# The reciprocal root of the MLP's variance: a power on GpSimd in place of a square root on ScalarE and a reciprocal on VectorE

## The chip, the cores and the metric

The kernel runs on all 8 cores of one Trainium2 chip. Every core runs the same program on its own images; there is no exchange between them. The metric is the device time of the slowest core in microseconds (us). A core has five engines that run their own instruction streams and meet through semaphores: TensorE (PE in the rows; PEld is its weight load), VectorE (DVE), ScalarE (ACT), GpSimd (POOL), and SyncE (SP), which issues the transfers. An instruction waits until its semaphores have reached their counts, and what stands behind it on the same engine waits with it.

## The reference, cut to what matters

Four blocks follow each other, each adding its result to x. The first two are Fourier attention layers whose last part is an MLP of two spectral convolutions. All norms are over the pixels of one image:

```python
def _inorm(x, g, b):
    m = jnp.mean(x, axis=(-2, -1), keepdims=True)
    v = jnp.var(x, axis=(-2, -1), keepdims=True)
    return (x - m) * jax.lax.rsqrt(v + EPS) * g + b

def _fno_layer(x, w, ws, bs, out_hw, norm_gb=None, act=False):
    skip = ...                                   # x times a scalar, plus a bias
    fno = _spec_conv(x, w, out_hw)               # FFT, 64 x 33 kept modes times w, inverse FFT
    if norm_gb is not None:
        fno = _inorm(fno, norm_gb[0], norm_gb[1])
    y = fno + skip
    return jax.nn.gelu(y, approximate=False) if act else y

m = _fno_layer(an, wM0, ..., (norm_g[3], norm_b[3]), act=True)
m = _fno_layer(m, wM1, ..., (norm_g[4], norm_b[4]), act=False)
output = _inorm(m, norm_g[5], norm_b[5]) + attention
```

So an MLP needs, for every image, three times the reciprocal root of a variance: after the first convolution, after the second, and of the sum at the end. The third block is an up- and down-sampling convolution, the fourth a spectral convolution; neither has such a norm.

## The kernel before, in words

A core holds 32 images of 128 x 128 pixels in SBUF, image rows on the 128 partitions. The two attention layers are a loop over L. The MLP of a layer is a software pipeline of 26 steps (`STEPS = NM + 10`) over 16 units (`NM`): a unit is four images, 8 units go through the first convolution and 8 through the second. The order on each engine is the order in which the code of its block is written; nothing is rearranged afterwards.

In step i, TensorE transforms unit i forward along one axis (L1046), makes the second transform of unit i-1 (L1059, L1060), the inverse of unit i-2 (L1071) and the last inverse of unit i-3 (L1080). ScalarE copies the results out of PSUM (L779, L780, L792, L807) and applies the Gelu to unit i-7 (L786), which is the input of the forward transform in step i+1. VectorE multiplies by the modes (L1409, L1410), GpSimd adds the two products (L662). VectorE takes statistics of what comes out (L395), applies the norm (L400) and adds the skip (L1391).

Norm factors are made for two units (8 images) at a time, in a round. `round_of(i)` says which steps have one: a "first" round for the norm inside a convolution, in steps 6, 8, ..., 20, and a "second" one for the norm at the end, in steps 17, 19, 21 and 23, twelve in all. Each works on 8 columns of [128, 8]:
- TensorE averages over partitions (`pe_mean`, L322), VectorE forms squares and deviations (`dve_var_in`, L339 to L342), TensorE averages again (`pe_var`, L328);
- ScalarE takes the square root of variance plus epsilon from PSUM into SBUF (`act_std`, L333), in the same step, ahead of that step's Gelu;
- VectorE takes the reciprocal (`dve_rstd`, L346) in the next step, and makes scale and shift from it (`affine`, L358 to L363; a second round adds L1384).

In steps 18 to 25 ScalarE applies the last scale and shift image by image (L800) and GpSimd adds the result to x (L669); after the last of these the next layer begins with a group norm on VectorE (L373), which needs all of x. The attention norms and the group norms take their roots with the same helper on ScalarE. In a step's code the place of `act_std` is this:

```python
if round_of(i - 1):
    act_std(act, 8, round_of(i - 1)[2])
if 0 <= i - 7 < NU:
    o = 512 * (i - 7)
    act.wait_ge(S["pre_gelu"], L * NU + i - 6)
    nc.scalar.activation(..., ACT.Gelu).then_inc(S["gelu_ready"], 1)
```

Of the kernel before, what the change touches and what calls it, by code (L numbers as in the profile page):

```python
# [18 lines left out]
EPS = 1e-5  # L19
# [110 lines left out]
def build(nc, io):  # L130
# [6 lines left out]
    with ctx:  # L137
        SB = 53200
        NLOW = 8216
# [56 lines left out]
        assert BI + 32 <= NLOW  # L196
# [77 lines left out]
        def par(L, col):  # L274
# [3 lines left out]
            stats_taken mean_ready var_in var_ready std_ready dve_order pool_order  # L278
# [16 lines left out]
        rounds = {"mean": 0, "var_in": 0, "var": 0, "std": 0, "rstd": 0}  # L295

        def nth(stage):

            rounds[stage] += 1
            return rounds[stage]  # L300
# [43 lines left out]
        def dve_rstd(dve, C, o=0):  # L344
            dve.wait_ge(S["std_ready"], nth("rstd"))
            link(nc.vector.reciprocal(sb[:, RS + o:RS + o + C], sb[:, RS + o:RS + o + C]), dve, "dve")  # L346

# [207 lines left out]
        def _(gp):  # L555
# [7 lines left out]

            gp.wait_ge(S["taps_loaded"], 16)
# [18 lines left out]
            for L in range(NL):  # L583
# [70 lines left out]
                for i in range(STEPS):  # L654
                    if 1 <= i <= NM:

                        k = L * NM + i - 1
                        b_ = k % 2
                        gp.wait_ge(S["gb_used"], k + 1)
                        if k >= 2:  # L660
                            gp.wait_ge(S["zc_psum"], k - 1)
                        nc.gpsimd.tensor_tensor(sb[:, SP + 264 * b_:SP + 264 * b_ + 264], sb[:, T1 + 264 * b_:T1 + 264 * b_ + 264],  # L662
                                                sb[:, T2 + 264 * b_:T2 + 264 * b_ + 264], add).then_inc(S["sp_ready"], 1)
                    if NU <= i - 10 < NM:
# [30 lines left out]
        def _(act):  # L695
# [3 lines left out]
            for L in range(NL):  # L699
# [70 lines left out]
                for i in range(STEPS):  # L770
# [10 lines left out]
                    if round_of(i - 1):  # L781
                        act_std(act, 8, round_of(i - 1)[2])
# [20 lines left out]
                    if 0 <= i - 3 < NM:  # L803
                        k = L * NM + i - 3
                        o = HH + 512 * ((i - 3) % NU)
                        act.wait_ge(S["h_psum"], k + 1)
                        nc.scalar.activation(sb[:, o:o + 512], bank[3][:, :], ACT.Copy).then_inc(S["h_ready"], 1)  # L807

# [403 lines left out]
        def _(dve):  # L1212
# [4 lines left out]

            v.memset(sb[:, EPSC:EPSC + 1], EPS).then_inc(S["sel_cast"], 1)
            dve.wait_ge(S["x_loaded"], 64)
            dve.wait_ge(S["consts_loaded"], 96)  # L1220
            for L in range(NL):
# [144 lines left out]
                for i in range(STEPS):  # L1366
# [4 lines left out]
                    if ready:  # L1371
                        kind, gg, place = ready
                        g = gg % (NU // 2)
                        dve_rstd(dve, 8, place)
# [25 lines left out]
                    if 0 <= i - 1 < NM:  # L1400
# [5 lines left out]
                        if k >= 2:  # L1406
# [4 lines left out]
                                        at(WI + 66 * j, [[0, 4], [33, 2], [1, 33]]), mult).then_inc(S["gb_used"], 1)  # L1411
                    if i < 3:
# [150 lines left out]
```

## Time and profile before

| | |
|---|---|
| median of 3 runs | 1155.66 us (1152.35 to 1156.15) |
| the profiled execution | 1152.81 us, span 1151.0 us on its slowest core (core 4) |
| spans of the 8 cores | 1141.8 to 1151.0 us |
| busy, share of the span | PE 70%, PEld 52%, DVE 61%, ACT 24%, POOL 28% |
| the chain that ended last, by engine | PE 53%, DVE 31%, SPq 4%, issue 4%, ACT 3% |
| ScalarE's table loads | 26, 1283 ns each |

Busy shares are averages over stages with different limits, so the table only says that no engine is the limit throughout. The chain goes back from the last instruction, at each step to what released it; ScalarE and GpSimd are hardly on it. "Issue" in it is time for which the profile shows no wait. All rows below are of core 4.

### The profile page before, as it was taken

How to read it: one execution, taken by the hardware profiler on the slowest of the kernel's cores; microseconds unless marked ns; L12 is line 12 of the kernel's file. 1: busy time of each engine (PE TensorE's matmuls, PEld its weight loads, DVE VectorE, ACT ScalarE, POOL GpSimd, SP SyncE). 2: the span in 40 equal slices, each digit the busy share in tenths (PEclk: the TensorE clock that was granted, in tenths of full speed). 3: DMA queues.
4: the chain of work that ended last, by engine and by line, in shares of the span. 5: the costliest groups of instructions: out<-in, count | busy, mean ns of one | idle time of the engine just before them, and what ended most of it. 6: DMA issues, size and time to landing. Idle time of an engine off the chain costs nothing.

```text
span 1151.0 us, 20211 instructions; the slowest of 8 cores (1141.8 to 1151.0 us)
## 1 busy us (share of the span) xinstructions
PE 809.7 (70%) x8188; PEld 597.9 (52%) x8188; DVE 704.5 (61%) x1732; ACT 276.0 (24%) x598; POOL 325.6 (28%) x438
## 2 busy tenths in 40 slices
PE   0156779998998205567999899721949999667746
PEld 0054365677997205436567799710324444347744
DVE  2867968858778687796885887867202112324332
ACT  0022001223475401200122347440101111052100
POOL 5952407850111296230784011131000000300000
PEclk9997678988899556777998889855979999878968
DMA  7028011120000001901110000005952210033781
GB/s 192 0 73 117 1 49 36 46 80 1 1 2 1 1 0 48 137 5 50 36 48 14 1 1 1 1 0 139 213 127 64 72 46 1 1 75 79 151 158 26
DMA packets 84522, 60.30 MB, mean 52 GB/s; under 512 B 49032, under 2 KB 69676, under 8 KB 84300
## 3 DMA queue, kind: packets, MB, share of 16 engines
q1 hardware_dynamic: 84429, 59.01, 23.4%
q8 instruction: 65, 1.06, 0.4%
q14 instruction: 28, 0.23, 0.1%
HBM read 47.17 MB, written 8.86 MB: 49 GB/s over the span
## 4 chain that ended last, share of the span: by engine, by line
PE 53%; DVE 31%; SPq 4%; issue 4%; ACT 3%; DMA 3%; POOL 0%; DVEq 0%; ACTq 0%
DVE columns L1267 8%; PE bank L1092 5%; PE bank L1001 5%; DVE columns L400 4%; PE bank L968 4%; PE bank L1110 4%; PE bank L1046 3%; DVE low_columns L395 3%; PE bank L1169 3%; PE bank L947 2%; PE bank L1060 2%; PE bank L1059 2%; PE bank L980 2%; PE bank L1187 2%; DVE low_columns L373 2%
## 5 line engine op out<-in xcount | busy, mean ns | idle before, releaser
L653 POOL TENSOR_TENSOR columns<-columns 128x128 f32<-128x128 f32 (+1 forms) x272 | 121.4, 448 | 84.3 <-DVE columns L1317 82.7
L1317 DVE TENSOR_TENSOR columns<-bank,columns 128x384 f32<-128x384 f32 (+1 forms) x272 | 126.6, 536 | 17.8 <-PE bank L968 17.5
L322 PE MATMUL bank<-low_columns 128*128 128x8 f32 (+2 forms) x136 | 26.8, 313 | 132.1 <-DVE low_columns L395 73.2
L1432 DVE SCALAR_TENSOR_TENSOR columns<-bank,columns 128x512 f32<-128x512 f32 x40 | 26.1, 688 | 142.6 <-ACT columns L818 142.6
L1092 PE MATMUL bank<-x_rows,up_mats 120*128 120x512 f32 x160 | 77.7, 629 | 34.1 <-DMA x_rows<-scratch_x 34.1
L1267 DVE TENSOR_TENSOR columns<-columns,bank 128x1024 f32<-128x1024 f32 x44 | 96.6, 2268 | 0.0
L322 PEld LDWEIGHTS bank<-low_columns 128*128 128x128 f32 x136 | 24.7, 257 | 135.5 <-DVE low_columns L395 76.3
L400 DVE TENSOR_SCALAR columns<-columns,low_columns 128x128 f32<-128x128 f32 x256 | 92.2, 433 | 0.8
L662 POOL TENSOR_TENSOR columns<-columns 128x264 f32<-128x264 f32 x32 | 24.5, 766 | 205.3 <-DVE columns L1410 183.9
L927 PE MATMUL bank<-columns 128*32 128x256 f32 x432 | 40.9, 532 | 43.8 <-DVE columns L1267 43.5
L1092 PEld LDWEIGHTS bank<-x_rows,up_mats 120*128 120x128 f32 x160 | 29.9, 197 | 76.4 <-issue 61.1
L968 PE MATMUL bank<-columns,low_columns 96*128 96x384 bf16 (+1 forms) x272 | 64.6, 336 | 7.0 <-DVE columns L1317 2.9
L690 POOL MEMSET columns<- 128x12544 f32 x1 | 10.6, 10552 | 204.3 <-DVE low_columns L1437 204.3
L395 DVE BATCH_NORM_STATS2 low_columns<-columns 128x6 f32<-128x128 f32 x320 | 67.5, 278 | 1.2
L1001 PE MATMUL bank<-columns 128*32 128x128 f32 (+1 forms) x1632 | 59.6, 281 | 0.4 <-POOL columns L653 0.3
L557 POOL TENSOR_TENSOR columns<-columns 128x576 f32<-128x576 f32 (+3 forms) x44 | 53.0, 1205 | 10.1 <-DMA columns<-in_vf 6.9
L1060 PE MATMUL bank<-low_columns,columns 128*128 128x66 f32 x256 | 51.3, 283 | 0.0
L927 PEld LDWEIGHTS bank<-columns 128*32 128x32 f32 x432 | 16.9, 153 | 65.7 <-issue 32.1
L1059 PE MATMUL bank<-low_columns,columns 128*128 128x66 f32 x256 | 50.8, 282 | 0.0
L1110 PE MATMUL bank<-columns 128*32 128x512 f32 x448 | 49.9, 594 | 0.0
L818 ACT ACTIVATE columns<-bank 128x512 f32<-128x512 f32 x40 | 22.1, 599 | 113.9 <-PE bank L1097 113.9
L1001 PEld LDWEIGHTS bank<-columns 128*32 128x32 f32 x1632 | 41.1, 112 | 13.9 <-ACT columns L752 9.2
(185 smaller groups left out, 1682.6 us busy)
## 6 DMA issues: line engine op xcount, KB each, us to landing
x_rows<-scratch_x SPq DMA_DIRECT2D x24, 418.8 KB
columns<-in_w3r SPq DMA_DIRECT2D x12, 520.0 KB, 11.0
columns<-in_w3i SPq DMA_DIRECT2D x12, 520.0 KB, 12.9
columns<-scratch_xb SPq DMA_DIRECT2D x32, 192.0 KB
scratch_xn<-columns SPq DMA_DIRECT2D x2, 2048.0 KB, 10.3
columns<-scratch_xn SPq DMA_DIRECT2D x8, 512.0 KB, 11.0
low_columns<-in_w3r SPq DMA_DIRECT2D x4, 520.0 KB, 11.6
low_columns<-in_w3i SPq DMA_DIRECT2D x4, 520.0 KB, 13.5
```

Source lines behind the costliest of these rows:

```text
L395: last = nc.vector.bn_stats(sb[:, st + 6 * j:st + 6 * j + 6], sb[:, src + n * 128:src + n * 128 + 128])
L400: last = nc.vector.tensor_scalar(sb[:, dst + n * 128:dst + n * 128 + 128], sb[:, src + n * 128:src + n * 128 + 128], sb[:, s_at + n - n0:s ...
L653: nc.gpsimd.tensor_tensor(form(1), form(0), form(1), add).then_inc(S["comb_ready"], 1)
L927: last = mm(bank[4][32 * r:32 * r + 32, 0:256], at(X2 + tf + j, [[NX2, 32]]), sb[:, o:o + 256], start=j + f == 0, stop=j == KJ - 1 and f = ...
L968: mm(bank[REP[r]][:, 0:3 * KY * nk], sb[0:96, SEL:SEL + 512].bitcast(bf16)[:, 128 * c:128 * c + 128], moving, start=True, stop=True).then_ ...
L1001: last = mm(bank[3 + 3 * (kk % 2)][32 * r:32 * r + 32, n * part:n * part + n], sb[:, at_ + 32 * c:at_ + 32 * c + 32], at(BX + 384 * (k % N ...
L1059: mm(dst, sb[:, o:o + 128], cst(C_FB1, 66), start=True, stop=False)
L1060: last = mm(dst, sb[:, o + 64:o + 192], cst(C_FB2, 66), start=False, stop=True)
L1092: mm(bank[k % 4][:, :], up_mats[0:3 * RX, 128 * shifts:128 * shifts + 128], at_part(x_rows, BLK * (k % (2 * NB)) + 3 * shifts, [[NP_, 4], ...
L1110: last = mm(bank[4][32 * block_:32 * block_ + RY, :], back(1 if block_ == 0 else 0, dq), at(o, [[NP_, 4], [1, W]]), start=dq == 0, stop=dq ...
L1267: last = v.tensor_tensor(at(ZZ + 3072 * (k % 2) + 1024 * f, [[32, 32], [1, 32]]), at(X2 + j + KJ * f, [[0, 32], [NX2, 32]]), pat(j // 5, 9 ...
L1317: v.tensor_tensor(sb[:, o:o + n], bank[(0, 1, 2, 7)[c % 4]][:, 0:n], sb[:, x:x + n], mult).then_inc(S["bx_ready"], 1)
```

## The change

The twelve rounds of an MLP get their reciprocal root in another way. VectorE adds epsilon to the variance and writes it from PSUM to SBUF (`dve_var_out`), in the step of the round, behind its products with the modes and ahead of the statistics of the first convolution. GpSimd raises that to the power -0.5 (`pool_rstd`), the exponent from a column of constants that is read for all 8 columns, behind its sum of products and ahead of its addition into x. VectorE waits for the result where it had the reciprocal, in the next step. ScalarE's root leaves the MLP loop. The other norms stay as they are.

```diff
+        POWER = BI + 32
...
+        def dve_var_out(dve, C, o=0):
+
+            dve.wait_ge(S["var_ready"], nth("rstd"))
+            nc.vector.tensor_scalar(sb[:, RS + o:RS + o + C], bank[7][:, VAR + o:VAR + o + C], EPS, None, add).then_inc(S["std_ready"], 1)
+
+        def pool_rstd(gp, C, n, o=0):
+
+            gp.wait_ge(S["std_ready"], n)
+            nc.gpsimd.tensor_tensor(sb[:, RS + o:RS + o + C], sb[:, RS + o:RS + o + C], at(POWER, [[0, C]]), ALU.pow).then_inc(S["rstd_ready"], 1)
...
         @block.gpsimd
...
+                    if round_of(i - 1):
+
+                        pool_rstd(gp, 8, 4 * (L + 1) + nth("pool"), round_of(i - 1)[2])
                     if NU <= i - 10 < NM:
...
         @block.scalar
...
-                    if round_of(i - 1):
-                        act_std(act, 8, round_of(i - 1)[2])
                     if 0 <= i - 7 < NU:
...
+                rounds["std"] += NM // 2 + NU // 2
...
         @block.vector
...
+            v.memset(sb[:, POWER:POWER + 1], -0.5).then_inc(S["power_ready"], 1)
...
                     if ready:
                         kind, gg, place = ready
                         g = gg % (NU // 2)
-                        dve_rstd(dve, 8, place)
+                        dve.wait_ge(S["rstd_ready"], nth("powered"))
...
+                    if round_of(i - 1):
+                        dve_var_out(dve, 8, round_of(i - 1)[2])
                     if i < 3:
```

The new lines shift the numbers: in the changed kernel's order below L779 has become L794, L780 L795, L786 L799, L792 L805, L807 L820, L1409 and L1410 L1424 and L1425, L395 L406, L400 L411, L1391 L1406.

ScalarE in step 8, the first Gelu step with a round, before (the L779 and L780 copies, the round, the Gelu, and two copies):

```order
L779 ACTIVATE columns<-bank 128x4x128 [waits gb_psum,ga_psum]
L780 ACTIVATE columns<-bank 128x4x64
L333 ACT_TABLE_LOAD
L333 ACTIVATE low_columns<-bank,low_columns 128x8 [waits var_ready]
L786 ACT_TABLE_LOAD
L786 ACTIVATE columns<-columns 128x512 [waits pre_gelu]
L792 ACTIVATE columns<-bank 66x512 [waits h_psum,zc_psum]
L807 ACTIVATE columns<-bank 128x512 [waits h_psum]
```

And the same place now:

```order
L794 ACTIVATE columns<-bank 128x4x128 [waits gb_psum,ga_psum]
L795 ACTIVATE columns<-bank 128x4x64
L799 ACTIVATE columns<-columns 128x512 [waits pre_gelu]
L805 ACTIVATE columns<-bank 66x512 [waits h_psum,zc_psum]
L820 ACTIVATE columns<-bank 128x512 [waits h_psum]
```

The root and both table loads are gone. The order has no further table load on ScalarE until the group norm that follows the loop, where one now stands ahead of the root.

VectorE at the end of step 8 and the start of step 9, before (products with the modes, statistics, reciprocal, factors):

```order
L1409 TENSOR_TENSOR columns<-bank,low_columns 128x264 [waits sp_ready,gb_psum]
L1410 TENSOR_TENSOR columns<-bank,low_columns 128x264
L395 BN_STATS low_columns<-columns 128x6 [waits h_ready]
L395 BN_STATS low_columns<-columns 128x6 x3
L346 RECIPROCAL low_columns<-low_columns 128x8 [waits std_ready]
L358 TENSOR_SCALAR low_columns<-low_columns 128x8 [waits dve_order]
L359 SCALAR_TENSOR_TENSOR low_columns<-low_columns 128x8 [waits dve_order]
```

And now:

```order
L1424 TENSOR_TENSOR columns<-bank,low_columns 128x264 [waits sp_ready,gb_psum]
L1425 TENSOR_TENSOR columns<-bank,low_columns 128x264
L352 TENSOR_SCALAR low_columns<-bank 128x8 [waits var_ready]
L406 BN_STATS low_columns<-columns 128x6 [waits h_ready]
L406 BN_STATS low_columns<-columns 128x6 x3
L369 TENSOR_SCALAR low_columns<-low_columns 128x8 [waits rstd_ready]
L370 SCALAR_TENSOR_TENSOR low_columns<-low_columns 128x8 [waits dve_order]
```

One small instruction has come ahead of the statistics (L352), one has gone behind them (the reciprocal), and the first factor waits for GpSimd instead of ScalarE.

VectorE at the end of step 21 and the start of step 22, now (norm and skip of a unit, its statistics, the added instruction, the factors of the next step):

```order
L1406 SCALAR_TENSOR_TENSOR columns<-columns,low_columns 128x512 [waits dve_order]
L406 BN_STATS low_columns<-columns 128x6 [waits dve_order]
L406 BN_STATS low_columns<-columns 128x6 x3
L352 TENSOR_SCALAR low_columns<-bank 128x8 [waits var_ready]
L369 TENSOR_SCALAR low_columns<-low_columns 128x8 [waits out_ready,rstd_ready]
L370 SCALAR_TENSOR_TENSOR low_columns<-low_columns 128x8 [waits dve_order]
```

Before, the reciprocal stood between the statistics and the factors here. Now the added instruction, whose result GpSimd needs, stands directly ahead of the instruction that needs GpSimd's.

## Rows read from the trace of the kernel before

**Rows 1.** The page's head.

```profile
span 1151.0 us, 20211 instructions; the slowest of 8 cores (1141.8 to 1151.0 us)
```

**Rows 2.** Stretches: length, busy us of PE, PEld, DVE, ACT, POOL, granted clock, DMA.

```profile
320.00:362.00 42.00, 40.03 (x354) 39.08 (x354) 33.78 (x128) 30.74 (x50) 6.00 (x8) 1.00 0.01 2
362.00:405.00 43.00, 15.11 (x82) 13.68 (x80) 30.59 (x133) 16.97 (x43) 11.19 (x11) 0.60 0.00 1
```

**Rows 3.** Chain of waits in step 8 and after: start us, us, what.

```profile
320.46 1.27 issue
321.74 0.64 ACT columns L786
322.42 1.16 PE bank L1046 x8
...
327.08 0.89 PE bank L1046 x8
```

**Rows 4.** Timeline of steps 8 to 10: start us, us, instruction [idle before <-releaser].

```profile
320.44 1.28 ACT L786 ACT_TABLE_LOAD   x1
...
321.17 0.75 POOL L662 TENSOR_TENSOR columns<-columns 128x264 f32<-128x264 f32 x1 [4.64 <-DVE columns L1410]
...
321.78 0.19 DVE L346 RECIPROCAL low_columns<-low_columns 128x8 f32<-128x8 f32 x1
...
322.42 1.16 PE L1046 MATMUL bank<-low_columns,columns 128*128 128x128 f32 x8 [0.48 <-ACT columns L786]
...
325.35 0.43 DVE L1409 TENSOR_TENSOR columns<-bank,low_columns 128x264 f32<-128x264 f32 x1 [0.65 <-PE bank L1060]
...
328.36 0.17 DVE L339 COPY low_columns<-bank 128x8 f32<-128x8 f32 x1 [1.46 <-PE bank L322]
...
332.85 1.16 PE L1046 MATMUL bank<-low_columns,columns 128*128 128x128 f32 x8 [0.48 <-ACT columns L786]
```

**Rows 5.** Table loads on ScalarE, grouped by line: xcount | busy us, mean ns | idle before.

```profile
L333 ACT ACT_TABLE_LOAD x13 | 16.7, 1283 | 8.8 <-PE bank L328 8.6
...
L786 ACT ACT_TABLE_LOAD x10 | 12.8, 1283 | 0.2
```

**Rows 6.** GpSimd's two-input additions, grouped by line and shape.

```profile
L653 POOL TENSOR_TENSOR columns<-columns 128x128 f32<-128x128 f32 x256 | 116.9, 457 | 82.3 <-DVE columns L1317 80.7
...
L662 POOL TENSOR_TENSOR columns<-columns 128x264 f32<-128x264 f32 x32 | 24.5, 766 | 205.3 <-DVE columns L1410 183.9 <-PE bank L1071 21.4
```

**Rows 7.** Timeline of steps 16 and 17.

```profile
359.07 0.17 DVE L339 COPY low_columns<-bank 128x8 f32<-128x8 f32 x1 [0.70 <-PE bank L322]
...
363.21 0.75 POOL L662 TENSOR_TENSOR columns<-columns 128x264 f32<-128x264 f32 x1 [4.79 <-DVE columns L1410]
...
364.63 0.23 DVE L358 TENSOR_SCALAR low_columns<-low_columns 128x8 f32<-128x8 f32 x1
```

**Rows 8.** Timeline of steps 21 to 25, the end of the loop.

```profile
387.13 0.17 DVE L339 COPY low_columns<-bank 128x8 f32<-128x8 f32 x1 [1.11 <-PE bank L322]
...
387.71 0.20 DVE L346 RECIPROCAL low_columns<-low_columns 128x8 f32<-128x8 f32 x1
...
391.47 0.18 DVE L346 RECIPROCAL low_columns<-low_columns 128x8 f32<-128x8 f32 x1
...
397.31 1.02 PE L328 MATMUL bank<-low_columns 128*128 128x8 f32 x4 [0.76 <-DVE low_columns L342]
...
398.53 4.71 ACT L800 ACTIVATE columns<-columns,low_columns 128x128 f32<-128x128 f32 x12
...
398.90 0.23 DVE L358 TENSOR_SCALAR low_columns<-low_columns 128x8 f32<-128x8 f32 x1
...
399.64 0.17 DVE L1384 TENSOR_TENSOR low_columns<-low_columns 128x8 f32<-128x8 f32 x1
```

**Rows 9.** Timeline of TensorE in step 6.

```profile
302.69 1.02 PE L322 MATMUL bank<-low_columns 128*128 128x8 f32 x4 [1.58 <-DVE low_columns L395]
```

**Rows 10.** The stretch behind it, columns as in rows 2.

```profile
303.00:308.00 5.00, 5.00 (x25) 5.00 (x25) 1.34 (x7) 0.00 (x0) 0.00 (x0) 0.50 0.01 3
```

More of the change, by code:

```diff
@@ L138, in build @@
         SB = 53200
-        NLOW = 8216
+        NLOW = 8224
         with nc.sbuf_tensor("low_columns", [128, NLOW], f32) as low_columns, nc.sbuf_tensor("columns", [128, SB - NLOW], f32) as columns:
@@ L195, in build @@
         BI = WI + 2 * 66
-        assert BI + 32 <= NLOW
+        POWER = BI + 32
+        assert POWER + 1 <= NLOW
         XA = NLOW
@@ L277, in build @@
         names = """x_loaded consts_loaded weights_loaded sel_cast
-            stats_taken mean_ready var_in var_ready std_ready dve_order pool_order
+            stats_taken mean_ready var_in var_ready std_ready power_ready rstd_ready dve_order pool_order
             gn_ready xn_ready a_form b_form hi_ready r1_ready mid_ready r2_ready lo_ready parts_moved a_psum
@@ L293, in build @@
         S = {n: ctx.enter_context(nc.semaphore(n)) for n in names}
-        rounds = {"mean": 0, "var_in": 0, "var": 0, "std": 0, "rstd": 0}
+        rounds = {"mean": 0, "var_in": 0, "var": 0, "std": 0, "rstd": 0, "pool": 0, "powered": 0}
         def nth(stage):
@@ L560, in ts @@
                 link(nc.gpsimd.tensor_scalar(o, a, s1, s2, o1, o2) if s2 is not None else nc.gpsimd.tensor_scalar(o, a, s1, None, o1), gp, "pool")
+            gp.wait_ge(S["power_ready"], 1)
             gp.wait_ge(S["taps_loaded"], 16)
```

## The prediction

> **What bounds the kernel now.** I read the page's first part first: over the span of 1151.0 us [rows 1] no engine is busy throughout, so what limits the kernel changes from stage to stage and has to be read inside the stage that is changed. That stage is the MLP loop of 26 steps, once a layer; I read it in the first layer. The table by stretches shows two regimes: in the Gelu steps TensorE is 95% busy (40.03 of 42 us) at the full granted clock, and in the last 43 us it works 15.11 us, at 0.60, while VectorE works 30.59 [rows 2]. The chain of waits in order of time, read third, says what ends last in the first regime. Once every two steps it leaves TensorE: after the variance matmul and ScalarE's square root come 1.27 us that the chain calls issue, then the Gelu (0.64), and only then TensorE's next forward transform [rows 3]. The timeline names the 1.27: Sqrt and Gelu need different tables, and ScalarE loads one before the root, under TensorE's work, and one after it, at 320.44, on the chain; TensorE stands 0.48 us ahead of the L1046 matmuls at 322.42 [rows 4]. Two steps (a pair) take 332.85 - 322.42 = 10.43 us, and a layer has four such pairs. The page counts the loads: ten at the Gelu's line, five a layer, and thirteen at L333, the root's helper, ten of them in the MLP loops [rows 5].
>
> **The change, part by part.** Removed are twelve roots on ScalarE a layer, with the five loads before roots and four of the five before Gelus, and twelve reciprocals on VectorE. No DMA and no TensorE instruction moves. Added are twelve small VectorE instructions (variance plus epsilon, PSUM to SBUF) that wait for the variance matmul, and twelve powers on GpSimd, whose result VectorE waits for one step later. Call the time of one power P.
>
> No row shows a power, so P is bounded. GpSimd's plain two-input instruction takes 457 ns for 128 columns and 766 ns for 264: 2.27 ns a column and 166 ns fixed [rows 6]. For 8 columns that is 0.18 us, the low end: a power as cheap as an addition. The 2.27 ns pay for one arithmetic step in software. I assume that a power (logarithm, product, exponential) needs some forty, an assumption that no row shows: 0.166 + 8 x 40 x 0.00227 = 0.89 us. At a hundred steps it is 1.98, my upper end. The row that lies nearest to forty steps is the 766 ns one (264 columns are 33 steps for each of 8). I take P = 0.9.
>
> Gelu steps, the gain. TensorE's wait of 0.48 goes, and with it the slow restart (its L1046 group takes 1.16 us of the chain after the wait and 0.89 without [rows 3]), 0.75 together. TensorE alone then needs 10.43 - 0.75 = 9.7 us a pair: its inverse transforms (L1071, L1080) fill the time until the Gelu, which no longer stands behind the root and the load.
>
> Gelu steps, what is late next. VectorE idles 1.46 + 0.65 = 2.11 us of the pair [rows 4], so it works 8.32. Its wait for the mean can't fall below about 0.70, its value where TensorE was free [rows 7]: 9.02. The added instruction, 8 columns again, takes the place of the reciprocal (0.18 with 0.04 to the next) in VectorE's work, so 9.02 stays. Its own wait for the variance matmul costs nothing here: the root that follows that matmul was over by 320.44, before VectorE comes to it at about 321.1. Then comes the wait for the power. GpSimd's sum L662 runs 321.17 to 321.92; the power is queued behind it and is seen at 321.92 + P + 0.05. VectorE, with only four statistics behind the added instruction, is ready at about 321.78 + 0.22 = 322.00: it waits about P. Pair after: the larger of 9.7 and 9.0 + P. At 0.9 that is 9.9, a gain of 0.53, four times a layer: -2.1 us. On VectorE the factors, the scaling and the Gelu's input of the next step are queued behind this wait, so TensorE gets its stop back there, a little shorter.
>
> Last steps, the price. Affine factors start where the reciprocal ended; I compare their start.
> - Step 17: before, 364.63. GpSimd's last sum runs 363.21 to 363.96, the power is seen at 364.01 + P: later by P - 0.62, at 0.9 by 0.28 [rows 7].
> - Steps 18 to 21: nothing. Between the added instruction and the reciprocal's old place VectorE waits for the next mean and forms its variance: in step 21, the shortest, from 387.13 - 1.11 = 386.02 to 387.71, 1.7 us. Less 0.3 for the added instruction and two hops (0.08 to GpSimd, 0.05 back) that covers a power up to P = 1.4; beyond it the rest shows.
> - Step 22: before, 391.47 + 0.22 = 391.69, with the root long done. Now the added instruction stands at 391.47 directly ahead of the factors, ends at 391.64; the power starts at 391.72 and is wholly open: factors at 391.77 + P, later by P + 0.08, 0.98 [rows 8].
> - Step 24: the variance matmul ends at 398.33. Before, root and reciprocal followed, and factors started at 398.90. Now 398.67 + P, later by P - 0.23. In return ScalarE owed twelve L800 (4.71 us, to 403.24) after the root; four of them needed only older factors, were held by the root's wait alone, and now run earlier. Eight are left, 3.14 us, from 399.63 + P (factors done 0.91 after their start, by L1384 at 399.64 + 0.17): end at 402.77 + P, later by P - 0.47, 0.43 [rows 8]. GpSimd's last addition follows.
>
> Step 7's power lies under residual work that VectorE has behind it. The next group norm's Sqrt now needs a table load, but ScalarE has nothing to do between its last L800 and that root, and the load stands ahead of the root's wait there, so it is hidden; uncovered it would cost 1.28 us. GpSimd's additions into x (L669) are now queued behind powers of their own step, up to a step later; only the last two of them end the loop.
>
> Sum per layer: -2.1 + 0.28 + 0.98 + 0.43 = -0.4, as a rule 7P - 6.7 above P = 0.7 (four pairs and three late steps): zero at 0.96. For two layers -0.9 us. The profiled execution took 1152.81 us (span 1151.0, 1.8 around it); 1151.9 after. The median of the runs shown lies 2.85 above that execution, so I forecast 1154.8, rounded to 1155.
>
> **The rivals.** What this measurement can tell from no change is 0.3%, 3.5 us or 1.73 a layer: by 7P - 6.7 that is P between 0.71 and 1.21.
>
> *The power is cheap* (P below 0.71). For it: GpSimd's rows show a small fixed part and a good rate. Then TensorE's 9.7 decides the pair; at P = 0.18 the gain is 4 x 0.73 = 2.9, step 17 costs nothing, step 22 0.26, step 24 gives 0.29: -2.9 a layer, -5.9 in all, 1149.8.
>
> *The power is dear* (P above 1.21), the slower end: steps of a power wait for each other instead of streaming as an addition's columns do. Place: VectorE's wait ahead of the factors in every odd Gelu step and at steps 17, 22 and 24. At P = 2, 7 x 2 - 6.7 = 7.3 a layer, 1170 by the rule above. From P = 1.2 TensorE's gap in a pair passes the 0.48 of now, and at 2 it is 1.3; in the kernel before, a gap of 1.58 ahead of 302.69 was followed by a stretch at a granted clock of 0.50, the 1.2 GHz level [rows 9, 10], at which the same matmuls take twice as long. That would add a few us more. Against it: only 8 columns. The Trainium skill (GPSIMD Engine Reference, Performance pitfalls for Q7 kernels) says that an fp32 chain of dependent steps costs 4 cycles a step; at the 1.2 GHz that it gives, forty steps for 8 columns would be an estimated 1.07 us, P 1.23 and the time 1159. No row here shows such a chain.
>
> *One element at a time*: if GpSimd computes powers without its lanes, P leaves this scale; at 5 us the rule gives 7 x 5 - 6.7 = 28 a layer, 1210 and up. That GpSimd's additions run at 2.27 ns a column over 128 partitions speaks against it [rows 6].
>
> That the loads stay is not a way it can go: in the changed program ScalarE has no function of another table between the first Gelu and the next group norm, as its order shows.
>
> **Chances.** Forecast (P 0.71 to 1.21) 0.35; cheap 0.30; dear 0.31; one at a time 0.04. So faster 0.30, same 0.35, slower 0.35. The range leaves out the last, the far end of the dear power and little below 1149.8: 1149 to 1176. The forecast's own range is 1151 to 1159.
>
> **What would show it.** Right: no table load between L786's counterpart and the next group norm; pairs of 9.7 to 10.1 us; VectorE waiting for GpSimd ahead of the first affine instruction of odd Gelu steps, and 0.9 us longer at step 22; power rows of 0.7 to 1.2 us. Wrong: power rows outside that; pairs still 10.4 with another releaser ahead of L1046; VectorE waiting at steps 18 to 21; a granted clock below 1 in the Gelu steps.

## The result and the profile after

The changed kernel is slower: 1.0208 times the time before, with a 95% interval of 1.0169 to 1.0246. The profiled execution of after took 1177.32 us against 1152.81 us for the one shown of before. Some executions, two of the four of after among them, were longer, with one die's cores at a lower granted clock; the comparisons leave those out. The forecast was 1155 and its range ended at 1176, so the prediction missed, on the slow side.

The head of the page of after, and from its grouped part the row of the power (columns: xcount | busy us, mean ns | idle before, releaser):

```profile
span 1175.5 us, 20197 instructions; the slowest of 8 cores (1161.9 to 1175.5 us)
...
L357 POOL TENSOR_TENSOR low_columns<-low_columns 128x8 f32<-128x8 f32 x24 | 39.6, 1651 | 48.9 <-DVE low_columns L352 48.9
```

The span is 24.5 us longer than in [rows 1], and a power takes 1.65 us where the forecast stood on 0.9. GpSimd's powers cost 39.6 us of its time over the program, 24 times 1.65.

The table loads of ScalarE, grouped by line, against [rows 5] (L334 is the root's helper now, L799 the Gelu):

```profile
L334 ACT ACT_TABLE_LOAD x5 | 6.4, 1283 | 8.7 <-PE bank L329 8.6
...
L799 ACT ACT_TABLE_LOAD x2 | 2.6, 1283 | 0.0
```

So the loads did what the diff says: 13 became 5 at the root's line and 10 became 2 at the Gelu's, one a layer. That half of the prediction held, and 16 loads of 1.28 us, 20.5 us of ScalarE, went without making the kernel faster.

Where the time came from is read from GpSimd's timeline, because it has a mark in each step from 1 to 16: the product sum (L674 now, L662 before). The marks of steps 8, 10 and 16 in after, with the power behind that of step 10 and the last addition of the layer:

```profile
316.40 0.74 POOL L674 TENSOR_TENSOR columns<-columns 128x264 f32<-128x264 f32 x1 [4.39 <-DVE columns L1425]
...
327.00 0.75 POOL L674 TENSOR_TENSOR columns<-columns 128x264 f32<-128x264 f32 x1 [3.98 <-DVE columns L1425]
327.71 1.64 POOL L357 TENSOR_TENSOR low_columns<-low_columns 128x8 f32<-128x8 f32 x1
...
361.13 0.74 POOL L674 TENSOR_TENSOR columns<-columns 128x264 f32<-128x264 f32 x1 [5.44 <-DVE columns L1425]
...
411.70 1.26 POOL L684 TENSOR_TENSOR low_columns<-low_columns,columns 128x512 f32<-128x512 f32 x1 [0.28 <-ACT columns L813]
```

and the end of the same loop before:

```profile
403.32 1.26 POOL L669 TENSOR_TENSOR low_columns<-low_columns,columns 128x512 f32<-128x512 f32 x1 [0.28 <-ACT columns L800]
```

The four pairs run from the mark at 316.40 (step 8) to that at 361.13 (step 16): 44.73 us, against 363.21 - 321.17 = 42.04 before [rows 4, 7]. The last part runs to the end of the last addition: 412.96 - 361.13 = 51.83, against 404.58 - 363.21 = 41.37. Together that is 2.69 + 10.46 = 13.1 us a layer, 26.3 in two. On the two slowest cores the two loops, taken from the layer's first mark on, grew by 24.7 us, as steps 1 to 7 last 33.3 to 36.8 us by core and layer in both kernels; the span's 24.5 lies in them. One pair, 316.40 to 327.00, is 10.60, not the 9.7 to 10.1 that the forecast named.

The chain of waits in order of time shows what ends last in a pair now (start us, us, what):

```profile
326.58 0.35 DVE columns L1425
327.71 1.65 POOL low_columns L357
329.39 0.24 DVE low_columns L369
331.34 0.76 DVE columns L1406
332.13 0.64 ACT columns L799
332.81 1.16 PE bank L1060 x8
```

In [rows 3] the entry ahead of the Gelu was "issue", a table load of 1.27 us. The chain now goes through the power, 1.65 us, and through VectorE's factors (L369) and the Gelu's input (L1406) behind it.

The lengths below are taken as above, in us, and the experiments are read against them. "Pairs" is the four pairs together, "last part" what follows up to the last addition. Each figure is that of most cores and layers; brackets show where some of the 16 (8 cores, two layers) lie clearly apart.

| kernel | pairs | last part |
|---|---|---|
| before | 42.04 | 41.37 (43.2 in 2) |
| after | 44.73 (44.5 in 5) | 51.82 |
| mul | 39.91 | 42.93 (45.9 to 46.0 in 5) |
| add_first | 44.1 to 44.7 | 49.71 |
| filler | 44.09 | 49.55 |
| tiny_add | 44.71 (44.1 to 44.5 in 6) | 47.15 |
| tiny_add_filler | 44.08 | 44.88 (to 45.2) |
| mul_tiny_add | 39.91 | 40.97 (43.3 to 44.0 in 4) |
| power_to_14 | 44.1 to 44.7 | 45.25 |
| power_from_16 | 42.05 | 49.2 to 49.7 |
| gelu_first | 41.60 (to 42.2) | 43.9 (41.8 to 45.3) |
| before_fill | 42.05 | 39.9 to 40.5 (44.25 in 1) |
| before_fill6 | 42.04 | 39.65 |

### The profile page after: what moved, and what is told of

It is laid out like the page before. It is cut to its first block, busy times and chain, and to the rows that moved or that the text cites. A ratio compares the mean times of both kernels' runs of the same rounds, so it can differ in the third digit from the quotient of the medians.

```text
span 1175.5 us, 20197 instructions; the slowest of 8 cores (1161.9 to 1175.5 us)
## 1 busy us (share of the span) xinstructions
PE 827.3 (70%) x8188; PEld 611.9 (52%) x8188; DVE 713.1 (61%) x1733; ACT 250.4 (21%) x558; POOL 364.5 (31%) x462
## 4 chain that ended last, share of the span: by engine, by line
PE 51%; DVE 34%; issue 5%; SPq 4%; DMA 2%; ACT 2%; POOL 2%; DVEq 0%; ACTq 0%
DVE columns L1282 8%; DVE columns L411 5%; PE bank L1106 5%; PE bank L1015 4%; PE bank L982 4%; PE bank L1124 4%; PE bank L1201 3%; PE bank L1183 3%; DVE low_columns L406 3%; PE bank L961 2%; PE bank L994 2%; PE bank L1060 2%; DVE low_columns L384 2%; PE bank L323 2%; SPq L536 2%
## 5 line engine op out<-in xcount | busy, mean ns | idle before, releaser
L411 DVE TENSOR_SCALAR columns<-columns,low_columns 128x128 f32<-128x128 f32 x256 | 93.1, 441 | 0.8
L674 POOL TENSOR_TENSOR columns<-columns 128x264 f32<-128x264 f32 x32 | 24.5, 767 | 192.9 <-DVE columns L1425 180.4
L941 PE MATMUL bank<-columns 128*32 128x256 f32 x432 | 41.7, 541 | 43.3 <-DVE columns L1282 43.0
L406 DVE BATCH_NORM_STATS2 low_columns<-columns 128x6 f32<-128x128 f32 x320 | 68.0, 280 | 1.2
L357 POOL TENSOR_TENSOR low_columns<-low_columns 128x8 f32<-128x8 f32 x24 | 39.6, 1651 | 48.9 <-DVE low_columns L352 48.9
L1074 PE MATMUL bank<-low_columns,columns 128*128 128x66 f32 x256 | 52.9, 291 | 0.0
L1073 PE MATMUL bank<-low_columns,columns 128*128 128x66 f32 x256 | 52.5, 289 | 0.0
L568 POOL TENSOR_TENSOR columns<-columns 128x576 f32<-128x576 f32 (+3 forms) x44 | 44.9, 1021 | 11.9 <-DMA columns<-in_vf 8.7
## 6 DMA issues: line engine op xcount, KB each, us to landing
low_columns<-in_w3i SPq DMA_DIRECT2D x4, 520.0 KB, 13.1
```

The lines of the kernel that those rows point to most:

```text
L406: last = nc.vector.bn_stats(sb[:, st + 6 * j:st + 6 * j + 6], sb[:, src + n * 128:src + n * 128 + 128])
L411: last = nc.vector.tensor_scalar(sb[:, dst + n * 128:dst + n * 128 + 128], sb[:, src + n * 128:src + n * 128 + 128], sb[:, s_at + n - n0:s ...
L941: last = mm(bank[4][32 * r:32 * r + 32, 0:256], at(X2 + tf + j, [[NX2, 32]]), sb[:, o:o + 256], start=j + f == 0, stop=j == KJ - 1 and f = ...
L1074: last = mm(dst, sb[:, o + 64:o + 192], cst(C_FB2, 66), start=False, stop=True)
```

## The experiments

**mul: is it the length of the power?** The power becomes a product of the same form; the MLP's factors are then other numbers, and everything else stays.

```diff
-            nc.gpsimd.tensor_tensor(..., at(POWER, [[0, C]]), ALU.pow)
+            nc.gpsimd.tensor_tensor(..., at(POWER, [[0, C]]), mult)
```

> The changed kernel with the power replaced by a product with the same column (the MLP's norm factors are then wrong; every instruction, wait and queue stays). The product should take about 0.2 us instead of 1.65. Theory 'size alone' (every loss comes from the length of the power, by the rule 7P - 6.7 with its floor): 2.9 us a layer less than the kernel before, about 1150. Theory 'collision' (GpSimd's addition into x, now queued behind the power, holds VectorE's factor instructions): still collisions where factors follow directly, steps 22 and 24, about 1 us each, so about 1154. Theory 'clock' (the power's wait opens a gap on TensorE, after which its clock falls at step 16): the gap is gone, step 16 keeps the full clock.

Measured: ratio 0.9993 [0.997, 1.0015]. The whole loss goes with the length of the power, but the gain of a cheap power doesn't appear in the time. The pairs fell by 2.13 a layer; the last part stayed 1.56 above before, and there L369 still took 1.21 us instead of 0.23 at steps 22 and 24. So a second cost doesn't depend on the power's length alone.

That step 16 keeps the full clock came true in eleven of the 16 cores and layers only. In the other five the last part is 45.9 to 46.0, and the two slowest cores (4 and 7) have one such layer each, which takes the rest of the gain. On core 7 the granted clock is 1.00 from 349 to 354 us, 0.69 from 354 to 359 and 0.50 from 359 to 364, and VectorE waits for the mean of step 17:

```profile
363.24 0.17 DVE L340 COPY low_columns<-bank 128x8 f32<-128x8 f32 x1 [2.91 <-PE bank L323]
```

TensorE's gap ahead of the mean of step 16 was 0.89 us there. On core 0 it was 0.90, and the clock stayed at 1.00 through step 16; what decides between the two, no run here shows.

**add_first: the additions ahead of the power.** GpSimd's step is written with the addition into x first.

```diff
-                    if round_of(i - 1):
-                        pool_rstd(gp, 8, ...)
                     ...  (addition into x, L684)
+                    if round_of(i - 1):
+                        pool_rstd(gp, 8, ...)
```

> The changed kernel with GpSimd's addition into x (L684) put ahead of the power in each step instead of behind it. Theory 'collision': the factor instructions L369 and L342 of steps 19 to 24 lose their stretched 0.8 to 1.24 us, some 4 us a layer; about 1169 to 1170 instead of 1177 to 1180. Theory 'size alone': the power is as long and as open as before, no change, 1177 to 1180. Theory 'clock': no change.

Measured: ratio 1.018 [1.0156, 1.0203]; the last part 2.1 shorter, half of what was expected. The stretched instructions moved: L342 takes 0.17 at step 20 and L369 0.23 at steps 22 and 24, but still

```profile
382.55 1.22 DVE L369 TENSOR_SCALAR low_columns<-low_columns 128x8 f32<-128x8 f32 x1
...
395.25 1.23 DVE L369 TENSOR_SCALAR low_columns<-low_columns 128x8 f32<-128x8 f32 x1
```

in VectorE's timeline at steps 19 and 21. There the next step's addition is ready early and follows the power directly, just as the old one did. Another order on GpSimd is no cure where an addition is waiting anyway.

**tiny_add: the additions themselves.** The first six additions of a layer are cut to one column, so x is not complete; order and waits stay.

```diff
+                        n_ = 1 if k < 6 else 512
-                        nc.gpsimd.tensor_tensor(sb[:, x:x + 512], sb[:, x:x + 512], sb[:, h:h + 512], add)
+                        nc.gpsimd.tensor_tensor(sb[:, x:x + n_], sb[:, x:x + n_], sb[:, h:h + n_], add)
```

> The changed kernel with GpSimd's first six additions into x of a layer cut to one column instead of 512 (x is then incomplete); order, waits and the powers stay, the last two additions too. Theory 'collision': L369 of steps 19, 21, 22 and 24 takes 0.23 us instead of 1.22 to 1.24, L342 of step 20 takes 0.18 instead of 0.81; the stretch from GpSimd's last sum of products to the end of the loop falls from 51.8 us by 4 to 4.5 in each layer, about 1169. Theory 'size alone': the additions are beside the path, 51.8 stays, 1177.

Measured: 1172.01 in one run; last part 47.15, 4.67 shorter than after. The timeline of after shows what those 4.67 are, GpSimd and VectorE side by side:

```profile
375.69 1.64 POOL L357 TENSOR_TENSOR low_columns<-low_columns 128x8 f32<-128x8 f32 x1 [4.52 <-DVE low_columns L352]
377.28 1.30 POOL L684 TENSOR_TENSOR low_columns<-low_columns,columns 128x512 f32<-128x512 f32 x1
377.37 1.24 DVE L369 TENSOR_SCALAR low_columns<-low_columns 128x8 f32<-128x8 f32 x1
...
383.74 1.26 POOL L684 TENSOR_TENSOR low_columns<-low_columns,columns 128x512 f32<-128x512 f32 x1
384.02 0.17 DVE L341 TENSOR_TENSOR low_columns<-low_columns,bank 128x16 f32<-128x16 f32 x1
384.22 0.81 DVE L342 TENSOR_TENSOR low_columns<-low_columns 128x16 f32<-128x16 f32 x1
```

L369 begins 0.09 us after the addition and is held, as it is called below: it lasts until the addition's end, to 378.61 against 378.58. L342 does the same: to 385.03, with the addition's end at 385.00. L341, between them in time and with one operand in PSUM (bank), takes its usual 0.17. Not every VectorE instruction is held: the statistics (L406), with one operand read from SBUF, take their usual 0.87 beside the addition at 400.71. Five instructions a layer are held; their excess over 0.23 and 0.18 is 1.01, 0.63, 1.01, 0.99 and 0.99, together 4.63, which is the 4.67 measured. In tiny_add the same two places read

```profile
376.71 0.23 DVE L369 TENSOR_SCALAR low_columns<-low_columns 128x8 f32<-128x8 f32 x1
...
382.56 0.18 DVE L342 TENSOR_TENSOR low_columns<-low_columns 128x16 f32<-128x16 f32 x1
```

The Trainium skill (SBUF — State Buffer, Who interferes with whom) says that VectorE and GpSimd share a pair of SBUF ports as an exclusive lock. A VectorE instruction with two SBUF inputs contends with a GpSimd instruction that reads SBUF, and so does one in a 2-port mode, which a tensor_scalar can enter; the engine that comes second "fully blocks". The trace agrees, by the two ends that fall within 0.03 us of the addition's and by the PSUM operand that goes free.

**filler: TensorE's gap at step 16.** Eight useless matmuls stand ahead of the first mean of step 16, into a bank whose contents have all been read by then.

```diff
+                    if i == NM:
+                        pe.wait_ge(S["ga_ready"], L * NM + i)
+                        for j in range(8):
+                            mm(bank[0][...], sb[:, FF + 128 * j:...], cst(C_FA, 128), start=True, stop=True)
```

> The changed kernel with eight matmuls without use (about 1.8 us at full clock) on TensorE ahead of the mean of step 16, in the gap of 2.35 us after which the granted clock was 0.50. Theory 'clock': the clock stays at 1 through steps 16 and 17, VectorE's wait of 3.22 us for the mean in step 17 falls to about 1, some 2 us a layer; about 1173 to 1175. Theories 'size alone' and 'collision': no change, or up to 1 us a layer more if the matmuls delay the mean.

Measured: ratio 1.0139 [1.0104, 1.0174], against 1.0208 for after; pairs 0.64 and last part 2.27 shorter. In after TensorE stood still there (timeline of PE, then stretches: busy us of PE, PEld, DVE, ACT, POOL, granted clock, DMA):

```profile
355.71 1.02 PE L323 MATMUL bank<-low_columns 128*128 128x8 f32 x4 [2.35 <-DVE low_columns L406]
```

```profile
347.80:353.00 5.20, 5.20 (x50) 5.20 (x49) 3.44 (x14) 2.86 (x6) 2.36 (x2) 1.00 0.00 0
353.00:358.00 5.00, 2.65 (x15) 2.46 (x13) 3.79 (x18) 0.70 (x2) 0.74 (x1) 0.75 0.00 0
358.00:362.00 4.00, 4.00 (x21) 4.00 (x21) 3.79 (x14) 0.00 (x0) 0.87 (x2) 0.50 0.00 0
```

After a gap of 2.35 us the granted clock falls from 1.00 to 0.50, the 1.2 GHz level, and TensorE, which had slack, becomes what VectorE waits for. In step 17 that wait, for the mean, is 3.22 us:

```profile
365.20 0.17 DVE L340 COPY low_columns<-bank 128x8 f32<-128x8 f32 x1 [3.22 <-PE bank L323]
```

In the kernel before, the mean matmul of step 16 began 0.03 us after the transforms ahead of it had ended:

```profile
357.33 1.06 PE L1080 MATMUL bank<-low_columns,columns 66*128 66x128 f32 x8
358.42 0.61 PE L322 MATMUL bank<-low_columns 128*128 128x8 f32 x4
```

With the filler:

```profile
358.02 0.61 PE L323 MATMUL bank<-low_columns 128*128 128x8 f32 x4 [0.55 <-DVE low_columns L406]
```

```profile
357.00:362.00 5.00, 4.45 (x41) 4.26 (x40) 4.16 (x19) 0.17 (x1) 0.74 (x1) 1.00 0.00 0
```

The clock stays at 1.00 and step 17 waits 0.96 us for the power instead.

**tiny_add_filler: are the two costs separate?** Both edits in one kernel; x is not complete, as in tiny_add.

```diff
+                        n_ = 1 if k < 6 else 512     (as in tiny_add)
+                    if i == NM: ...                  (as in filler)
```

> The changed kernel with both cures: the first six additions into x cut to one column (x incomplete) and eight matmuls without use ahead of the mean of step 16. If clock and collision are separate causes their effects add: last part 51.8 - 4.7 - 2.3 = 44.8 us; what then stands over the 41.4 of the kernel before is the power's own wait in steps 17, 22 and 24 (by the prediction's terms at P = 1.65: 1.0 + 1.7 + 1.2 = 3.9, 45.3). If one hides the other: 46 to 47.

Measured: 1161.57 in one run; last part 44.88, which is 51.82 - 4.67 - 2.27 to the digit. They add on most cores and layers.

**mul_tiny_add: what a power as short as a product would have given, without the held instructions.** Both edits in one kernel.

```diff
+                        n_ = 1 if k < 6 else 512     (as in tiny_add)
-            ... ALU.pow
+            ... mult                                 (as in mul)
```

> A product in place of the power (MLP norm factors wrong) and the first six additions into x cut to one column (x incomplete): the change with a cheap operation and without collisions. By the prediction's terms at 0.2 us: Gelu steps at TensorE's own 9.6 to 9.7 a pair (7 to 15: 39.9), last part 41.0 to 41.4, about 2.5 us a layer under the kernel before. If something besides length, collision and clock costs time, the last part stays above 42.

Measured: 1148.83 in one run; pairs 39.91, last part 40.97, together 2.5 a layer below before. That is near the cheap rival's 2.9 a layer and its 1149.8. The pairs give 2.13, where four times 0.73 would be 2.9. In four of the 16 cores and layers the last part is 43.3 to 44.0, above the 42 that the expectation named; in the one looked at (core 2, first layer) the clock is at 0.67 around step 16 and step 17 waits 2.94 for the mean, as in mul.

**power_to_14 and power_from_16: the power in one half.** The power serves the rounds of steps 6 to 14, or those of steps 16 to 23; the other rounds keep root and reciprocal.

```diff
+        POWERED = lambda i: i < 16          (power_from_16: i >= 16)
+                        if POWERED(i): pool_rstd(...)
+                        if not POWERED(i): act_std(...)
+                        if POWERED(i - 1): dve.wait_ge(S["rstd_ready"], ...)
+                        else: dve_rstd(dve, 8, place)
```

> The power only in the rounds of steps 6 to 14 (the Gelu steps); the rounds of steps 16 to 23 take their root on ScalarE and the reciprocal on VectorE as before. Theory 'clock': the wait for the power of step 14 opens the gap on TensorE at step 16 all the same, so the last part, 41.4 us in the kernel before, is 43 to 44.5 though no power is in it; about 1162 to 1166. Theory 'size alone': the Gelu steps are 0.9 us a layer longer and the last part is 41.4; about 1157.

> The other half: root and reciprocal as before in the rounds of steps 6 to 14, the power in those of steps 16 to 23. Theory 'clock': without a power in the Gelu steps the gap ahead of step 16 is gone; steps 7 to 15 take 42.0 us as in the kernel before, and the last part keeps collisions and the open powers but not the slow step 16: 48.5 to 50 instead of 51.8. Theory 'the last part is slow for the power alone': 51.8 stays.

Measured for the first: 1168.44 in one run, pairs up to 44.73, last part 45.25, above what was expected. No power is left in that part: the last one, of step 14, starts at 347.41, and the mark of step 16 stands at 359.61. It is still 3.9 us longer than before. The stretches around that mark, and the wait of step 17, say why:

```profile
353.00:358.00 5.00, 3.81 (x18) 3.81 (x19) 3.75 (x17) 0.79 (x1) 0.75 (x1) 0.60 0.00 0
358.00:363.00 5.00, 5.00 (x26) 5.00 (x25) 2.19 (x10) 0.86 (x2) 0.75 (x1) 0.50 0.00 0
```

```profile
363.68 0.17 DVE L340 COPY low_columns<-bank 128x8 f32<-128x8 f32 x1 [3.37 <-PE bank L323]
```

It is a loss handed on: the power of step 14 makes a gap of 2.34 us on TensorE, the clock falls, and step 17 waits 3.37 for the mean, where the kernel before had no wait. The mean of step 18 follows with 1.12 instead of 0.70. So the clock alone costs 3.9 here. With the filler only 2.27 came back in the last part, in part because step 17's wait for its own power, 0.96, then lay open: in after the longer wait for the mean covers it. Measured for the second: 1166.54 in one run, pairs 42.05 as before, last part 49.2 to 49.7. Its some 8 us above before hold the 4.67 of the held instructions and 3.1 to 3.7 of open waits. The clock does not fall early: it is at 1.00 from 356.50 to 361.50, around the mark of step 16 at 357.40.

**sizes: what a power costs.** Useless powers and products of several widths follow at the end of GpSimd's program.

```diff
+            for n in (1, 8, 16, 32, 64, 128, 8):
+                tt(sb[:, S0:S0 + n], sb[:, S0:S0 + n], at(POWER, [[0, n]]), ALU.pow)
+            for n in (8, 8, 128):
+                tt(sb[:, S0:S0 + n], sb[:, S0:S0 + n], at(POWER, [[0, n]]), mult)
```

> The changed kernel with instructions without use at the end of GpSimd's stream: powers of 1, 8, 16, 32, 64, 128 and 8 columns, and products of 8, 8 and 128 columns, all 128 partitions. If a power is paid by the column (serial steps per column): 0.35 us for 1 column, 3.1 for 16, 6.1 for 32, about 24 for 128. If most of the 1.65 is a fixed start: about 1.5 for 1 column and little more for 32. Products: 0.18 to 0.2 for 8 columns, 0.46 for 128.

Measured, grouped by line and shape (xcount | busy us, mean ns | idle before):

```profile
L568 POOL TENSOR_TENSOR low_columns<-low_columns 128x64 f32<-128x64 f32 x1 | 10.5, 10520 | 0.1
...
L568 POOL TENSOR_TENSOR low_columns<-low_columns 128x32 f32<-128x32 f32 x1 | 5.4, 5417 | 0.1
...
L568 POOL TENSOR_TENSOR low_columns<-low_columns 128x16 f32<-128x16 f32 x1 | 2.9, 2895 | 0.1
L568 POOL TENSOR_TENSOR low_columns<-low_columns 128x1 f32<-128x1 f32 x1 | 2.5, 2489 | 0.1
```

From 16 to 64 columns the power grows by (10.520 - 2.895) / 48 = 0.159 us a column, about 70 times the 2.27 ns of an addition [rows 6], with some 0.35 us fixed. A product of 8 columns took 0.20 (mul). So the cost goes by the column and little of it is fixed, and at 1.65 us for 8 columns the rival of one element at a time, with its 5 us, is out. The row of one column, 2.49, doesn't fit the 0.35 that was expected; why is open.

**gelu_first: could the old kernel have had the gain by order alone?** From before: the root is put behind the Gelu in ScalarE's step.

```diff
-                    if round_of(i - 1):
-                        act_std(act, 8, round_of(i - 1)[2])
                     ...  (Gelu, L786)
+                    if round_of(i - 1):
+                        act_std(act, 8, round_of(i - 1)[2])
```

> The kernel before (root on ScalarE, reciprocal on VectorE) with ScalarE's root put behind the Gelu of the same step instead of ahead of it. Both table loads stay. If the gain of the Gelu steps is there for the order alone: pairs of 9.7 to 10.0 us instead of 10.43, 2 to 3 us a layer, about 1150 to 1152. Rival: the root comes 1.9 us later, VectorE waits for it 0.9 us ahead of the reciprocal and gives the gain back, 1155.

Measured: ratio 1.0027 [1.0012, 1.0043]: nothing gained. Three pairs take 9.99 as hoped, but the last one 11.66, so all four are only 0.44 shorter. The reciprocal waits for the root now, and the last part is some 2.5 longer (core 1):

```profile
334.83 0.20 DVE L346 RECIPROCAL low_columns<-low_columns 128x8 f32<-128x8 f32 x1 [0.82 <-ACT low_columns L333]
```

```profile
352.00:357.00 5.00, 5.00 (x28) 5.00 (x27) 3.59 (x13) 0.86 (x2) 0.75 (x1) 0.53 0.00 0
```

The kernel before had a granted clock of 1.00 at the same place, around the mark of step 16. Here TensorE stood still for 1.70 us ahead of the mean of that step, the clock fell, and the mean of step 17 was waited for 2.12 us. The pairs' gain was given back by the clock behind them, with no power in the program.

**before_fill and before_fill6: the clock alone.** From before: useless matmuls in TensorE's idle stretches of steps 17 to 22; the second kernel adds seven ahead of the mean of step 6, where the stop of [rows 9] was.

```diff
+                    if i == 6:                      (before_fill6 alone)
+                        for j in range(7): mm(bank[7][...], ...)
+                    if i > NM and round_of(i - 1):
+                        busy(3)
+                    if NM < i < NM + 7:
+                        busy(8 if i == NM + 1 else 13)      (before_fill: 12 if i == NM + 6 else 8)
```

> The kernel before with matmuls without use on TensorE in steps 17 to 22 (three between mean and variance, eight or twelve at the end of a step), to keep its clock up where it waits for VectorE. Theory 'clock': mean and variance matmuls of steps 18 to 23 take 0.5 to 0.6 us instead of 1.02, each mean is on the path, 2 to 3 us a layer; about 1150. Rival: the added matmuls stand ahead of mean or variance when these could start and cost as much, 1155 or more.

> The kernel before with matmuls without use on TensorE where its clock falls: seven ahead of the mean of step 6, three between mean and variance and eight or thirteen at the end of the steps from 17 to 22. Theory 'clock': the stretch from the first to the sixth product sum and on to the eighth is 21.7 + 11.9 us on every core and layer (some show 23.7 + 13.1 or 21.4 + 13.5), the last part 39.5 to 40.3 instead of 41.4; 3 to 6 us less on the slowest core, 1149 to 1152. Rival: the added work delays mean or variance as much as the clock gives, 1154 to 1156.

Measured: before_fill 0.9989 [0.9966, 1.0011], no difference, though its last part is 1 us shorter: in its profile the two slowest cores (1151.8 and 1152.2 us) took 34.9 and 36.8 us for steps 1 to 7 of the first layer, where most took 33.6, and the stop at step 6 lies there. The first of the two also had a last part of 44.25 in that layer. before_fill6 0.9936 [0.9912, 0.9959]: it beats both kernels. Its steps 1 to 7 take 33.0 to 33.3 on every core and layer, its last part 39.65, and its clock there (slowest core) is

```profile
362.00:402.00 40.00, 26.51 (x218) 24.74 (x216) 29.45 (x133) 14.44 (x38) 14.38 (x19) 0.88 0.00 1
```

against 0.60 in [rows 2]. TensorE's busy time rose from 15.1 to 26.5 us by useless work, and the loop is shorter.

## Why the prediction was wrong

The 13.1 us a layer come apart so, each figure from a difference of two kernels:

| part | us a layer | from |
|---|---|---|
| three pairs | +0.5 | after's 10.60 against before's 10.43 |
| last pair, wait for the power | +1.5 | filler: the pairs' 44.09 less 42.04, less 0.5 |
| held VectorE instructions | +4.7 | after less tiny_add |
| clock after the gap at step 16 | +2.9 | after less filler, both parts |
| open waits of the last steps | +3.5 | tiny_add_filler less before |

How much falls to the clock and how much to open waits depends on which is taken away first, as power_to_14 shows: at step 17 the wait for the mean covers that for the power.

- **The size of the power failed.** The step is "I assume that a power (logarithm, product, exponential) needs some forty", at 2.27 ns each: P = 0.9. Measured is 1.65, some 70 such lengths a column. The bounds 0.18 and 1.98 held it, but the value between them was chosen by the row "nearest to forty steps", and forty was itself assumed; with ends so far apart the slower end deserved more than the 0.35 it had. The Trainium skill (GPSIMD Engine Reference, Performance pitfalls for Q7 kernels) prices a chain of dependent steps at 4 cycles each, from which the prediction had an estimate of 1.23. The measured 1.65 lies above it and decides, though it is nearer to that estimate than to the 0.9 of the sum; how many steps a power takes, and so whether the rule holds, no run here shows.
- **The rule in P was good.** 7P - 6.7 at 1.65 gives 4.85 a layer. Without clock and held instructions the kernel measures 0.5 + 1.5 + 3.5 = 5.5. That they lie so close is luck in part: the pairs lost 2.0 where the rule has 0.9, the late steps 3.5 where it has 4.0. The pair was 9.0 + P = 10.65, measured 10.60. The waits it named are where it put them: 1.62 us ahead of the factors of an odd Gelu step, 1.76 at steps 22 and 24:

```profile
395.37 1.65 POOL L357 TENSOR_TENSOR low_columns<-low_columns 128x8 f32<-128x8 f32 x1 [3.55 <-DVE low_columns L352]
396.99 1.26 POOL L684 TENSOR_TENSOR low_columns<-low_columns,columns 128x512 f32<-128x512 f32 x1
397.06 1.22 DVE L369 TENSOR_SCALAR low_columns<-low_columns 128x8 f32<-128x8 f32 x1 [1.76 <-POOL low_columns L357]
```

- **The count of pairs, "four times a layer", failed.** Gains came three times: in mul three pairs took 9.69 against 10.43, close to the 0.73 worked out, and the last 10.86 against 10.73. In before TensorE stops for the Gelu in that pair too:

```profile
353.73 1.16 PE L1046 MATMUL bank<-low_columns,columns 128*128 128x128 f32 x8 [0.48 <-ACT columns L786]
```

  But VectorE works 9.67 of the pair's 10.73 us, against 8.03 of 10.42 in the pair ahead of it, and in mul it works the same 9.67. So nothing is gained at the last pair, and the power's wait is open: 1.5. Rows 4 and 7 held the sign: 363.21 - 321.17 = 42.04 is 0.3 more than four times 10.43.
- **Steps 18 to 21 "nothing" failed in its outcome, though no wait for the power stands there.** L369 shows no idle time before it at these steps, as the cover said, but it is held at steps 19 and 21, and L342 at step 20. The step that failed is the sentence that GpSimd's additions "are now queued behind powers of their own step" and that "only the last two of them end the loop". It costed the moved instructions by who waits for their results and not by what runs beside them: an addition that starts when the power ends starts just when VectorE takes that power up. That is 4.7 us a layer, the largest single part. The kernel before had one such row, 0.39 instead of 0.23 us, and it was not read:

```profile
390.79 1.26 POOL L669 TENSOR_TENSOR low_columns<-low_columns,columns 128x512 f32<-128x512 f32 x1 [4.29 <-ACT columns L800]
...
391.69 0.39 DVE L358 TENSOR_SCALAR low_columns<-low_columns 128x8 f32<-128x8 f32 x1
```

  L358 ends at 392.08, the addition at 392.05.
- **The clock was seen and left out of the sum.** The dear rival named the gap and the 0.50 behind it [rows 9, 10] as "a few us more"; it was 2.9 a layer. The sign that it named, "a granted clock below 1 in the Gelu steps", did not come: in after the clock is at 1.00 from 316 to 353. It fell at step 16, behind the last Gelu, where no forward transform is left for TensorE.
- **The loads went as predicted,** and the load of the next group norm follows ScalarE's last scaling, ahead of its root, as worked out:

```profile
408.42 3.20 ACT L813 ACTIVATE columns<-columns,low_columns 128x128 f32<-128x128 f32 x8 [6.24 <-DVE low_columns L1399]
411.64 1.28 ACT L334 ACT_TABLE_LOAD   x1
```

The dear rival had the right sign, the waits (5.5 of the 13.1) and the clock, at a chance of 0.31; the held instructions stood in no rival. At the measured P its rule gives 1152.8 + 9.7 = 1162.5 against the profiled 1177.3; the missing 14.8 are close to two layers of 4.7 + 2.9 = 15.2.

## What to carry to other kernels

An operation that no row shows should be priced on the chip or at its far bound before a change is built on it; here a small instruction of 8 columns weighed 1.65 us on a chain where 0.96 was break-even. When an instruction is queued ahead of others on GpSimd, look also at what VectorE does beside those others: a small VectorE instruction with its operands in SBUF lasted as long as the GpSimd one here. And where TensorE waits a little longer just ahead of a stretch in which it had slack, price that stretch at half clock; a few useless matmuls in the gap may be worth more than the change, though before_fill shows that some of them change nothing.

## What was not expected of the hardware

- A power on GpSimd costs 0.159 us a column over 128 partitions and some 0.35 fixed: 1.65 us for 8 columns, 10.52 for 64.
- A VectorE instruction of 0.23 us took 1.24 us beside a GpSimd addition, to the addition's end; with an operand in PSUM it kept its 0.17.
- Useless matmuls in the gaps of the old kernel gave a ratio of 0.9936, with a granted clock of 0.88 instead of 0.60 in the last part; with fewer of them (before_fill) it was 0.9989.
- After the same gap of 0.9 us on TensorE the clock fell on one core and stayed at 1.00 on another (mul); why is open.
- The first power of one column took 2.49 us, more than the 1.65 of eight; why is open.
